# A layer norm, linear attention and FWHT feed-forward kernel: the down product as seven half products, the second weights' sums made earlier and kept in DRAM

## The chip, the cores and the metric

The kernel runs as one program on all 8 NeuronCores of a Trainium2 chip, each core on its own 1024 of the 8192 tokens; the cores don't exchange data. The metric is the device time of the slowest core in microseconds, the median of several runs. The engines of a core are TensorE (PE), VectorE (DVE), ScalarE (ACT), GpSimd (POOL) and SyncE (SP); POOL and SP issue the DMA transfers, each on a queue of its own, and 16 DMA engines move the bytes of both queues.

## The reference

The layer takes x of 4 x 2048 tokens x 2048, and with xn = layernorm(x) gives

```python
s = attention(xn)                      # random-feature attention over heads
up_gate = xn @ W1.T                    # 8192 columns
up_lin = xn @ W3.T
hidden = silu(up_gate) * up_lin
hidden = fwht(hidden)                  # Walsh-Hadamard transform over the 8192, scaled by 1/sqrt(8192)
g = silu(hidden @ W2.T)                # back to 2048 columns
return x + s * g
```

All inputs and outputs are f32. The matmuls are done in bf16 with f32 sums.

## The kernel before

The kernel has an attention stage (to some 439 us in the profile), an up product and a down product. The change leaves the attention stage alone.

**Up product.** The 8192 hidden columns are 64 tiles `a` of 128, in 32 pairs `g`. For one pair the products of 1024 tokens with the columns of W1 (`z` = 0) and W3 (`z` = 1) are made by seven half products in place of eight (Winograd's form of Strassen's scheme): `products()` lists them, `product()` issues the 8 matmuls of one, 128x512 each, with the loaded weights in slots of `W` or sums of them that DVE makes in `weight_sum()`. ScalarE takes snapshots of partial results (`snapshot`) and silu; DVE adds in `output_sum()` and multiplies in `gate()`. A pair gives four gated blocks (`tc` the token half, `h` the tile of the pair). Each is multiplied by a 128x128 Hadamard matrix on TensorE (`hadamard()`, put between products by the table `beside`), and ScalarE copies it back to SBUF (`evict`). That is the FWHT inside a tile of 128. POOL loads the weights ahead, four loads of 1 MB of f32 in a pair, written as 512 KB of bf16, when slots of `W` come free.

**The FWHT across the 64 tiles** has six levels. Four are butterflies on the tiles (sum and difference, `butterfly()`), in DVE's order wherever `from_queue()` puts them: at most six in a pair. The last two levels are made on W2 in place of the activations.

**Down product.** The two levels left are moved to the weights: `quad_in()` and `quad_out()` make the sums and differences of four loaded W2 blocks on DVE (64 quads). `down()` multiplies each with four tiles for each of the eight token tiles: 64 x 8 x 4 matmuls of 128x512. Five tiles of each of three groups of 16 don't fit into SBUF, they are spilled to DRAM (`UD`) by SP and come back into `UF`. After 16 quads eight banks of PSUM are done; ScalarE takes silu, and `finish()` on DVE multiplies by the attention's output (`SD`, kept in DRAM) and adds x; SP stores.

**The seam.** The last two pairs (`LATE`) are interleaved in an order written out by hand, with butterflies on half tiles and the first quads among them, so that the down product can start while the last outputs are made.

DVE's order in one pair is: gate (g-1, 0, 1), weight sums and gate (g-1, 1, 0), butterflies, gate (g, 0, 0), butterflies, output sum (g, 1, 1) of z = 0, the next pair's first weight sums, the other output sums, the gate (g, 1, 1) and second weight sums, butterflies.

Of the kernel before, what the change touches and what calls it, by code (L numbers as in the profile page):

```python
# [8 lines left out]
F32 = mybir.dt.float32  # L9
# [6 lines left out]
DM = 2048  # L16
# [23 lines left out]
NWO = 32  # L40
NUP = NA * 2
NQUAD = 64
RING = 8
N_V, N_WO, N_UP, N_W2 = 24, 32, 48, 176
# [16 lines left out]
NLAST = 4  # L61
LATE = [NPR - 2, NPR - 1]
# [3 lines left out]
FAR = 5  # L66
NHOME = 3 * 16 + 2

def products():  # L70

    order = [(g, z, p) for g in range(NPR - 2) for p in range(7) for z in range(2)]
    order += [(g, z, p) for g in LATE for p in (A11B11, A12B21, S2T2, S1T1, S4B22) for z in range(2)]
    return order + [(g, z, p) for p in (S3T3, A22T4) for g in LATE for z in range(2)]

def outputs():

    order = [(g, tc, h) for g in range(NPR - 2) for tc, h in ((0, 0), (1, 1), (0, 1), (1, 0))]
    order += [(g, 0, h) for g in LATE for h in range(2)]  # L80
    return order + [(g, 1, h) for h in (1, 0) for g in LATE]

def butterflies():

    ready = [[] for _ in range(NA)]
    for a in range(NA):
        for bit in range(4):
# [7 lines left out]
def homes():  # L96

    ready = butterflies()
    first, spare, left = list(range(48)), [48], []
    for group in range(3):  # L100
        phys, free_home = first[:], spare[-1]
        for a in range(group * 16, group * 16 + 16):
            for i, j in ready[a]:
                phys[i], free_home = free_home, phys[i]
        spare.append(free_home)
        left.append(phys[group * 16 + 16 - FAR:group * 16 + 16])
    return first + [49] + left[0] + left[1] + left[2], spare, left

def build_program():  # L110
# [12 lines left out]
    W2 = din("W2Q", [NQUAD, 128, 2048])  # L123
# [14 lines left out]
    UD = nc.dram_tensor("UD", [3 * FAR, 128, TOK], BF16)  # L138
# [6 lines left out]
    HOME, SPARES, LEFT = homes()  # L145
# [17 lines left out]
    d_xr = [sem(f"d_xr{i}") for i in range(8)]  # L163
    d_sr = [sem(f"d_sr{i}") for i in range(4)]
    d_sz = sem("d_sz")
    d_o = [sem(f"d_o{i}") for i in range(8)]
# [11 lines left out]
    d_us, d_ur = [sem(f"d_us{i}") for i in range(3)], [sem(f"d_ur{i}") for i in range(FAR)]  # L178
    s_h, s_he, s_bf = sem("s_h"), sem("s_he"), sem("s_bf")
    s_wl, s_w2, s_dq, s_dn = sem("s_wl"), sem("s_w2"), sem("s_dq"), sem("s_dn")  # L180
# [5 lines left out]
    fctx = contextlib.ExitStack()  # L186
    XNTF = sb("XNTF", [128, NK * TOK], BF16, fctx)
    fctx.close()
    dctx = contextlib.ExitStack()
    W2T = [sb("W2T0", [128, 2048], BF16, dctx)]  # L190
    W2P = sb("W2P", [128, 2048], BF16, dctx)
    W2T += [sb(f"W2T{i}", [128, 2048], BF16, dctx) for i in range(1, 4)]
    SR = [sb(f"SR{i}", [128, 512], BF16, dctx) for i in range(4)]
    XRb = [sb(f"XR{i}", [128, 512], F32, dctx) for i in range(4, 8)]
    dctx.close()
    ctx.enter_context(nc.sbuf_tensor("XNTFhold", [128, NK * TOK], BF16))
# [46 lines left out]
    U = sb("U", [128, NHOME * TOK], BF16, uctx)  # L243
# [5 lines left out]
    SNZ = [sb(f"SNZ{i}", [128, 512], F32, uctx) for i in range(2)]  # L249
    uctx.close()  # L250
    ctx.enter_context(nc.sbuf_tensor("Uhold", [128, NHOME * TOK], BF16))
    UF = [sb(f"UF{i}", [128, TOK], BF16) for i in range(12)]
    XR = [sb(f"XR{i}", [128, 512], F32) for i in range(4)] + XRb
    UF += [sb(f"UF{i}", [128, TOK], BF16) for i in range(12, 15)]
    sb("SNhold", [128, 512], F32)
# [10 lines left out]
    def slot_of(n):  # L266

        if n < N_UP:
            return n % RING
        return (n - N_UP) % 6 if n < N_W2 else (4, 5, 2, 3, 0, 1, 6, 7)[(n - N_W2) % RING]  # L270

    LOADS = [[n for n in range(N_W2 + NQUAD) if slot_of(n) == i] for i in range(RING)]
# [11 lines left out]
    def t_sum(k, g, z):  # L284
# [3 lines left out]
        if k == 4 and g < NPR - 1:  # L288
            return W[:, 14336 + z * 1024:14336 + z * 1024 + 1024]
# [14 lines left out]
    def bank(g, p, z):  # L304

        role = {A12B21: 1, S1T1: 2, S4B22: 2}.get(p, 0)
        if g == NPR - 1 and role == 2:
            return 2 * 2 + z
        return 2 * ((g + role) % 3) + z

    def snap(g, k, z):
# [5 lines left out]
        return SNZ[z] if g == NPR - 1 else SNX[z]  # L317
# [11 lines left out]
    def u_home(a, lo, size):  # L329
        base = HOME[a] * TOK + lo  # L330
        return U[:, base:base + size]

    WB = (2, 3, 0, 1, 4, 5, 6, 7)
    def s_last(tt):

        return wslot(N_W2 + NQUAD - 8 + tt // 4, tt % 4 * 512, 512)

    DB = (4, 5, 0, 1, 2, 3, 6, 7)  # L340
# [26 lines left out]
    def sync_program(sp):  # L367
# [46 lines left out]

        def load_x(o):
            dc, tt = divmod(o, 8)
            sp.dma_start(XR[tt][:, :], bass.AP(XFFN, tt * 128 * DM + dc * 512, [[DM, 128], [1, 512]])
                         ).then_inc(d_xr[tt], 16)

        def load_s(o):  # L420
            dc, tt = divmod(o, 8)
            sp.dma_start(SR[o % 4][:, :], bass.AP(SD, tt * 128 * DM + dc * 512, [[DM, 128], [1, 512]])
                         ).then_inc(d_sr[o % 4], 16)

        for i in range(4):
            sp.wait_ge(d_s[i], 16 * (NWO // 4))
        for group in range(3):
            sp.wait_ge(s_bf, 2 * (WHOLE.index((group * 16 + 7, group * 16 + 15)) + 1))
            for i, home in enumerate(LEFT[group]):
                sp.dma_start(bass.AP(UD, (group * FAR + i) * 128 * TOK, [[TOK, 128], [1, TOK]]),  # L430
                             U[:, home * TOK:home * TOK + TOK]).then_inc(d_us[group], 16)

        def load_far(i):
            for group in range(3):
                sp.dma_start(UF[i * 3 + group][:, :],
                             bass.AP(UD, (group * FAR + i) * 128 * TOK, [[TOK, 128], [1, TOK]])
                             ).then_inc(d_ur[i], 16)

        for group in range(3):
            sp.wait_ge(d_us[group], 16 * FAR)  # L440
        sp.wait_ge(s_pr, MADE[NPR - 1, 1, S4B22])
        for i in range(FAR - 1):
            load_far(i)
        sp.wait_ge(s_pr, NPROD)
        sp.wait_ge(s_gate, NUP)
        load_far(FAR - 1)
        for o in range(8):
            load_x(o)
        for o in range(4):
            load_s(o)  # L450
        for dc in range(4):
            for tt in range(8):
                o = dc * 8 + tt
                sp.wait_ge(s_o, o + 1)
                sp.dma_start(bass.AP(OUT, tt * 128 * DM + dc * 512, [[DM, 128], [1, 512]]),
                             XR[tt][:, :]).then_inc(d_o[tt], 16)
                if o + 4 < 24:
                    load_s(o + 4)
            if dc < 3:
                for tt in range(8):  # L460
                    sp.wait_ge(d_o[tt], 16 * (dc + 1))
                    load_x((dc + 1) * 8 + tt)
            if dc == 2:
# [1027 lines left out]
```

## Time and profile before

| what | value |
|---|---|
| time, median of 3 runs | 1695.12 us (1692.23 to 1695.66) |
| profiled execution: span of the slowest core | 1690.4 us |
| spans of the eight cores | 1683.8 to 1690.4 us |
| TensorE busy | 1646.9 us, 7824 matmuls |
| VectorE busy | 952.1 us |
| ScalarE busy | 460.8 us |
| down product's matmuls (L828) | 2048, 365.2 + 129.7 us busy as the page groups them |
| up product's matmuls (L796) | 3584 |

The time of a run is taken outside the program and is a few microseconds more than the span from the first to the last instruction. Matmuls overlap: one lasts 379 ns, but the next starts sooner, so their spacing, not their length, gives the cost of one. "Busy" counts overlapped time once.

### The profile page before, as it was taken

How to read it: one execution, taken by the hardware profiler on the slowest of the kernel's cores; microseconds unless marked ns; L12 is line 12 of the kernel's file. 1: busy time of each engine (PE TensorE's matmuls, PEld its weight loads, DVE VectorE, ACT ScalarE, POOL GpSimd, SP SyncE).
4: the chain of work that ended last, by engine and by line, in shares of the span. 5: the costliest groups of instructions: out<-in, count | busy, mean ns of one | idle time of the engine just before them, and what ended most of it. 6: DMA issues, size and time to landing. Idle time of an engine off the chain costs nothing.

```text
span 1690.4 us, 24291 instructions; the slowest of 8 cores (1683.8 to 1690.4 us)
## 1 busy us (share of the span) xinstructions
PE 1646.9 (97%) x7824; PEld 759.1 (45%) x7824; DVE 952.1 (56%) x1556; ACT 460.8 (27%) x755; POOL 154.3 (9%) x294
## 2 busy tenths in 40 slices
PE   4999998999999999999999999999999999999998
PEld 2444443544444444444444444444444444444443
DVE  4577886542445646755566654765495453533533
ACT  2666771400133333333333333333310000100101
POOL 3111110001000000000000000000011000000000
PEclk9999999999999999999999999999999999999999
DMA  9787868355545445455446444464499494574711
GB/s 222 167 160 165 191 129 159 61 127 119 107 80 89 86 76 95 85 102 99 76 82 125 76 88 87 83 121 78 74 200 194 83 195 80 123 156 75 169 44 50
DMA packets 77978, 193.59 MB, mean 115 GB/s; under 512 B 17648, under 2 KB 26608, under 8 KB 75808
## 3 DMA queue, kind: packets, MB, share of 16 engines
q0 software_dynamic: 37152, 133.71, 45.5%
q1 hardware_dynamic: 40704, 58.33, 12.5%
q8 instruction: 67, 1.10, 0.3%
q14 instruction: 55, 0.45, 0.1%
HBM read 300.69 MB, written 16.61 MB: 188 GB/s over the span
## 4 chain that ended last, share of the span: by engine, by line
PE 90%; DMA 5%; DVE 3%; SPq 1%; issue 1%; ACT 0%; POOL 0%; DVEq 0%; ACTq 0%; POOLq 0%
PE p L796 45%; PE p L828 26%; PE p L605 6%; PE p L743 5%; DMA BC<-RD 2%; PE p L697 2%; PE p L757 2%; PE p L621 1%; DMA RD<-NM 1%; SPq L389 1%; DMA W<-WKQ 1%; DVE BN L1037 1%; DMA XT<-XATT 1%; DVE NM L1093 1%; PE pt L588 1%
## 5 line engine op out<-in xcount | busy, mean ns | idle before, releaser
L796 PE MATMUL p<-XNTF,W 128*128 128x512 bf16 x2040 | 465.9, 379 | 0.0
L828 PE MATMUL p<-W2T,U 128*128 128x512 bf16 x1568 | 365.2, 379 | 2.3 <-DVE W2T L1279 2.0
L796 PEld LDWEIGHTS p<-XNTF,W 128*128 128x128 bf16 x2040 | 199.6, 98 | 240.6
L828 PEld LDWEIGHTS p<-W2T,U 128*128 128x128 bf16 x1568 | 153.3, 98 | 187.7 <-issue 3.2
L796 PE MATMUL p<-XS,W 128*128 128x512 bf16 x1024 | 236.7, 379 | 0.0
L605 PE MATMUL p<-XNTA,W 128*128 128x512 bf16 x768 | 176.9, 384 | 2.0 <-ACT XNTA L874 1.4
L796 PEld LDWEIGHTS p<-XS,W 128*128 128x128 bf16 x1024 | 100.2, 98 | 120.8
L1278 DVE TENSOR_TENSOR W2T<-W2P 128x1024 bf16<-128x1024 bf16 x64 | 44.3, 692 | 190.9 <-PE p L828 189.1
L1218 DVE TENSOR_TENSOR SNX<-SNX,p 128x512 f32<-128x512 f32 x62 | 42.6, 687 | 172.4 <-PE p L796 170.9
L498 POOL DMA_DIRECT2D W<-W x128 | 67.6, 528 | 743.9 <-PE p L796 674.2
L1010 ACT ACTIVATE SIL<-p 128x512 bf16<-128x512 f32 x32 | 19.1, 597 | 421.7 <-PE p L828 408.2
L828 PE MATMUL p<-W2T,UF 128*128 128x512 bf16 x480 | 129.7, 379 | 0.0
L605 PEld LDWEIGHTS p<-XNTA,W 128*128 128x128 bf16 x768 | 75.2, 99 | 91.9 <-issue 7.1
L1235 DVE TENSOR_TENSOR U<-SIL,p 128x512 bf16<-128x512 bf16 x64 | 43.9, 685 | 119.1 <-PE p L796 119.0
L1211 DVE TENSOR_TENSOR W<-W 128x1024 bf16<-128x1024 bf16 x160 | 104.1, 683 | 1.0 <-PE p L796 1.0
L942 ACT CAST U<-p 128x512 bf16<-128x512 f32 x128 | 75.1, 587 | 88.9 <-PE p L757 88.9
L955 ACT COPY p<-p 128x512 f32<-128x512 f32 x64 | 36.5, 571 | 224.1 <-PE p L796 224.1
L1246 DVE TENSOR_TENSOR U<-U 128x1024 bf16<-128x1024 bf16 (+1 forms) x144 | 90.7, 630 | 12.2 <-ACT U L942 4.4
L1247 DVE TENSOR_TENSOR U<-U 128x1024 bf16<-128x1024 bf16 (+1 forms) x144 | 89.9, 624 | 0.0
L1262 DVE TENSOR_TENSOR W2P<-W 128x1024 bf16<-128x1024 bf16 x128 | 82.7, 687 | 6.2 <-DVE W2T L1279 0.5
L743 PE MATMUL p<-W,MIXT 128*128 128x512 bf16 x384 | 83.0, 379 | 0.0
L828 PEld LDWEIGHTS p<-W2T,UF 128*128 128x128 bf16 x480 | 46.9, 98 | 56.7
(108 smaller groups left out, 1508.5 us busy)
## 6 DMA issues: line engine op xcount, KB each, us to landing
W<-W POOLq DMA_DIRECT2D x128, 512.0 KB, 6.3
W<-W2Q POOLq DMA_DIRECT2D x64, 512.0 KB, 9.8
W<-WKQ POOLq DMA_DIRECT2D x24, 512.0 KB, 9.8
BC<-RD SPq DMA_DIRECT2D x48, 256.0 KB, 5.9
W<-WO POOLq DMA_DIRECT2D x16, 512.0 KB, 9.1
XR<-XFFN SPq DMA_DIRECT2D x32, 256.0 KB, 21.6
OUT<-XR SPq DMA_DIRECT2D x32, 256.0 KB, 4.3
XT<-XFFN POOLq DMA_DIRECT2D x6, 1024.0 KB, 7.1
```

The lines of the kernel that those rows point to most:

```text
L498: g.dma_start(wslot(n, 0, 2048), bass.AP(src, j * 128 * 2048, [[2048, 128], [1, 2048]])).then_inc(d_w[slot_of(n)], 16)
L605: ins = t.matmul(P[2 + u % 2][:, :], wslot(n, k * 128, 128), free(XNTA, c * 4 * DM + k * 128, (DM, 4), (1, 128), row=NK * TOK), start=(k = ...
L743: ins = t.matmul(P[WB[r]][:, :], MIXT[:, m * 1024 + r * 128:m * 1024 + r * 128 + 128], wslot(n, (m % 4) * 512, 512), start=(m == 0), stop= ...
L796: ins = t.matmul(P[b][:, :], w, x_part(p, k), start=(k == 0 and p in (A11B11, S1T1)), stop=(k == 7), skip_group_check=True)
L828: ins = t.matmul(P[DB[tt]][:, :], rows, W2T[i % 4][:, hi * 512:hi * 512 + 512], start=(i % 16 == 0 and hi == 0), stop=(i % 16 == 15 and hi ...
L942: a.copy(u_home(2 * g + h, tc * 512, 512), P[6 + w % 2][:, :]).then_inc(s_he, 1)
L1211: v.tensor_tensor(out, one, two, op=ALU.subtract).then_inc(s_tw, 1)
L1235: v.tensor_tensor(u_home(a, tc * 512, 512), SIL[w % 2][:, :], other[:, :], op=ALU.mult).then_inc(s_gate, 1)
L1246: v.tensor_tensor(U[:, spare * TOK + lo:spare * TOK + lo + size], one, two, op=ALU.add).then_inc(s_bf, 1)
L1247: v.tensor_tensor(two, one, two, op=ALU.subtract).then_inc(s_bf, 1)
L1262: ins = v.tensor_tensor(W2P[:, half:half + 1024], W[:, slot:slot + 1024], W[:, slot + 1024:slot + 2048], op=op)
L1278: v.tensor_tensor(free(W2T[i % 4], 0, (1024, 2), (1, 512), row=2048), lo, up, op=ALU.add)
```

## The change

The down product itself becomes seven half products. The 1024 tokens and the 2048 output columns are each cut into halves, and the 64 tiles into a left half (0 to 31) and a right half (32 to 63), which is a 2x2 by 2x2 block product; Winograd's form needs seven products P1 to P7, each over 32 steps `kp` of 512 tokens x 1024 columns, in the order P5, P3, P1, P6, P7, P4, P2. For that

- all six levels of the butterflies are done on the activations: five in the up product and at its end (`TAKEN` and `REST`, 31 left for after the last pair), the sixth (`top()`) beside P5 and P3;
- DVE makes four sums for each of 32 blocks of W2 (`quad_sums()`), one block in each pair of the up product, from a load of 2 MB by POOL (`load_quads`); SP stores them in DRAM (`TD`, 1 MB of bf16 a pair, `keep_sums`). P5, P6, P7 and P4 load these back ("T"); P3, P1 and P2 load W2 itself as f32 ("B");
- the tiles of the left half are spilled to DRAM (32 tiles) and loaded back in halves (`load_left`);
- DVE makes the differences of activations (`left_difference`, `s3_s2`); ScalarE copies product results out of PSUM (`keep_product`), DVE adds them to later products (`add_kept`), and one of them goes through DRAM (`XD`);
- the written-out order of the last two pairs is dropped; the last Hadamards stand between matmuls of P5.

The diff, without declarations and memory layout:

```diff
-        order = [(g, tc, h) for g in range(NPR - 2) for tc, h in ((0, 0), (1, 1), (0, 1), (1, 0))]
+    return [(g, tc, h) for g in range(NPR) for tc, h in ((0, 0), (1, 1), (0, 1), (1, 0))]
...
+def windows():
+    ready, queue, taken = butterflies(), [], []
+    for g in range(NPR):
+        first, queue = queue[:3], queue[3:]
+        if g > 0:
+            queue = queue + ready[2 * g - 2] + ready[2 * g - 1]
+        second, queue = queue[:2], queue[2:]
+        third, queue = queue[:1], queue[1:]
+        taken.append((first, second, third))
+    return taken, queue + ready[NA - 2] + ready[NA - 1]
...
+    P5, P3, P1, P6, P7, P4, P2 = range(7)
+    WEIGHTS = {P5: ("T", 0), P3: ("B", 3), P1: ("B", 0), P6: ("T", 3), P7: ("T", 1), P4: ("T", 2), P2: ("B", 2)}
+    def unit_done(n):
+        r, u = divmod(n, UNITS)
+        return (s_dq, (UNITS - 1) * r + u + 1) if u < UNITS - 1 else (s_dn, 8 * r + 8)
...
 SP
+        def keep_sums(kp):
+            sp.wait_ge(s_tp, kp + 1)
+            sp.dma_start(bass.AP(TD, ...), free(PB[kp % 2], 0, (1024, 4), (1, 1024), row=4096))
+        for g in range(NPR):
+            done = [...TAKEN[:g]...] + TAKEN[g][0] + TAKEN[g][1]
+            while spilled < 32 and (STORED[spilled][0], STORED[spilled][0] + 16) in done:
+                spill(spilled)
+                spill(spilled + 1)
+                spilled += 2
+            if g == NPR - 2: ... load_left(kp, 1) for the first NFREE
+            if g == NPR - 1: ... load_left(kp, 1) for the next 8
+            keep_sums(g)
 ...
+        for kp in range(32):
+            load_left(kp, 0)
 POOL
+        def load_down(n):
+            r, u = divmod(n - N_W2, UNITS)
+            kind, q = WEIGHTS[r]
+            if kind == "T":
+                src = bass.AP(TD, (q * UNITS + u) * 128 * 2048, [[2048, 128], [1, 2048]])
+            else:
+                src = bass.AP(W2, 2 * u * 128 * 4096 + q * 1024, [[4096, 128], [128 * 4096, 2], [1, 1024]])
+        def load_quads(kp):
+            if kp >= 2:
+                g.wait_ge(d_ts[kp % 2], 16 * (kp // 2))
+            g.dma_start(PB[kp % 2][:, :], bass.AP(W2, kp * 128 * 4096, [[4096, 128], [1, 4096]]))
+        g.wait_ge(s_sx, 1)
+        for i in range(4):
+            g.wait_ge(d_s[i], 16 * (NWO // 4))
+        load_quads(0)
-        for n in range(N_UP + 6, N_W2):
+        for n in range(N_UP + 6, N_W2 + 6):
             ...
             load(n)
+            if h == 0 and z == 1 and pair + 1 < NPREP:
+                load_quads(pair + 1)
...
+        for n in range(N_W2 + 8, N_W2 + 7 * UNITS):
+            g.wait_ge(*unit_done(n - 8 - N_W2))
             load(n)
 PE
+        for r in range(7):
+            for kp in range(8 if r == P5 else 0, 28):
+                ready(r, kp)
+                for b in range(8):
+                    if kp == 0:
+                        bank_free(r, b)
+                    ins = down(r, kp, b)
+                if kp % 2 == 1:
+                    ins.then_inc(s_dq, 1)
+            for kp in range(28, 32):
+                ready(r, kp)
+            for b in range(8):
+                for kp in range(28, 32):
+                    ins = down(r, kp, b)
+                    if b == 7 and kp == 29:
+                        ins.then_inc(s_dq, 1)
+                ins.then_inc(s_dn, 1)
 DVE
+        def quad_sums(kp):
+            part = [PB[kp % 2][:, q * 1024:q * 1024 + 1024] for q in range(4)]
+            v.wait_ge(d_pb[kp % 2], 16 * (kp // 2 + 1))
+            v.tensor_tensor(part[0], part[1], part[0], op=ALU.subtract).then_inc(s_pt, 1)
+            v.tensor_tensor(part[1], part[3], part[1], op=ALU.subtract).then_inc(s_pt, 1)
+            v.wait_ge(s_pt, 3 * kp + 1)
+            v.tensor_tensor(part[3], part[3], part[0], op=ALU.subtract).then_inc(s_pt, 1)
+            v.wait_ge(s_pt, 3 * kp + 3)
+            v.tensor_tensor(part[2], part[2], part[3], op=ALU.subtract).then_inc(s_tp, 1)
-            from_queue(2)
+            for i, j in TAKEN[g][0]:
+                butterfly(i, j)
             gate(g, 0, 0)
-            from_queue(2)
+            for i, j in TAKEN[g][1]:
+                butterfly(i, j)
+            quad_sums(g)
             output_sum(g, 1, 1, 0)
...
-            from_queue(2)
+            for i, j in TAKEN[g][2]:
+                butterfly(i, j)
+        for i, j in REST:
+            butterfly(i, j)
+        for kp in range(32):
+            left_difference(kp)
+            top(kp)
+        for kp in range(32):
+            s3_s2(kp)
+        for o in range(8):
+            add_kept(o)
+        for o in range(8):
+            finish(o)
+        for o in range(8, 16):
+            add_kept(o)
+        for o in range(8, 24):
+            finish(o)
+        for b in range(8):
+            add_kept(24 + b)
+            if b > 0:
+                finish(24 + b - 1)
+        finish(31)
```

## Rows read from the trace of the kernel before

**Rows 1.** The page, busy us of an engine (share of the span), instructions.
```profile
PE 1646.9 (97%) x7824; PEld 759.1 (45%) x7824; DVE 952.1 (56%) x1556; ACT 460.8 (27%) x755; POOL 154.3 (9%) x294
```

**Rows 2.** The cores: span, mean granted clock of TensorE.
```profile
core 7: 1690.4 us, clock 0.996
```

**Rows 3.** The chain of waits in order of time: start us, us, what.
```profile
921.55 8.63 PE p L796 x40
...
946.59 8.63 PE p L796 x40
...
1271.01 414.57 PE p L828 x1920
```

**Rows 4.** TensorE's timeline at the seam: start us, us, [idle before <-releaser].
```profile
1238.39 0.38 PE L757 MATMUL p<-U,H128s 128*128 128x512 bf16 x1 [0.64 <-DVE U L1235]
...
1240.76 1.89 PE L828 MATMUL p<-W2T,U 128*128 128x512 bf16 x8 [0.25 <-DVE U L1247]
...
1271.01 29.30 PE L828 MATMUL p<-W2T,U 128*128 128x512 bf16 x135 [2.04 <-DVE W2T L1279]
```

**Rows 5.** TensorE's timeline in a pair of the up product.
```profile
912.11 0.38 PE L757 MATMUL p<-U,H128s 128*128 128x512 bf16 x1
912.33 5.34 PE L796 MATMUL p<-XNTF,W 128*128 128x512 bf16 x24
```

**Rows 6.** VectorE's timeline in the same pair, which holds six butterflies.
```profile
892.43 0.68 DVE L1246 TENSOR_TENSOR U<-U 128x1024 bf16<-128x1024 bf16 x1
...
893.82 0.69 DVE L1246 TENSOR_TENSOR U<-U 128x1024 bf16<-128x1024 bf16 x1
...
896.41 0.69 DVE L1235 TENSOR_TENSOR U<-SIL,p 128x512 bf16<-128x512 bf16 x1 [1.30 <-PE p L796]
...
905.26 0.69 DVE L1218 TENSOR_TENSOR SNX<-SNX,p 128x512 f32<-128x512 f32 x1 [5.56 <-PE p L796]
905.86 0.69 DVE L1211 TENSOR_TENSOR T1z<-W 128x1024 bf16<-128x1024 bf16 x1
906.47 0.68 DVE L1211 TENSOR_TENSOR W<-W 128x1024 bf16<-128x1024 bf16 x1
...
907.99 0.69 DVE L1235 TENSOR_TENSOR U<-SIL,SNX 128x512 bf16<-128x512 bf16 x1
```

**Rows 7.** DMA queues from 889 to 914.1: packets, MB, share of 16 engines.
```profile
q0 software_dynamic: 568, 2.07, 50.1%
```

**Rows 8.** DMA queues from 1240 to 1270.
```profile
q0 software_dynamic: 1114, 4.08, 75.3%
q1 hardware_dynamic: 1118, 2.04, 26.1%
```

**Rows 9.** DMA from 711 to 721: SP's queue; issues, KB each, us to landing.
```profile
q1 hardware_dynamic: 638, 1.17, 30.6%
...
W<-W POOLq DMA_DIRECT2D x2, 512.0 KB, 7.7
```

**Rows 10.** POOL's timeline, first pair and a later pair: weight loads as issued.
```profile
444.68 0.53 POOL L498 DMA_DIRECT2D W<-W  x1 [4.11 <-DVE W L1211]
446.40 0.53 POOL L498 DMA_DIRECT2D W<-W  x1 [1.19 <-PE p L796]
...
896.85 0.53 POOL L498 DMA_DIRECT2D W<-W  x1 [1.20 <-PE p L796]
```

**Rows 11.** Tile W from 880 to 950: landing of its loads.
```profile
DMA to landing us min/median/max: 5.1/6.7/8.9
```

**Rows 12.** VectorE's timeline in the first pair of the up product.
```profile
455.81 0.68 DVE L1211 TENSOR_TENSOR W<-W 128x1024 bf16<-128x1024 bf16 x1
```

**Rows 13.** All engines' timeline at the end.
```profile
1685.19 0.38 PE L828 MATMUL p<-W2T,U 128*128 128x512 bf16 x1
...
1686.49 0.42 DVE L1296 TENSOR_TENSOR W<-SIL,W 128x512 bf16<-128x512 bf16 x1 [0.43 <-ACT SIL L1010]
1687.09 0.69 DVE L1299 TENSOR_TENSOR XR<-XR,W 128x512 f32<-128x512 f32 x1 [0.17 <-DVE W L1296]
```

More of the change, by code:

```diff
@@ L87, in butterflies @@
     for a in range(NA):
-        for bit in range(4):
+        for bit in range(5):
             size = 2 << bit
@@ L93, in butterflies, with homes, butterfly @@
     return ready
[L96 to L107, printed above, removed]
+def windows():
[8 more added lines that the diff above has]
+    return taken, queue + ready[NA - 2] + ready[NA - 1]
+def homes(taken, rest):
+    where, home, moves = {}, [], {}
+    spare, idle, stored = FIRST + 32, [FIRST + 33 + i for i in range(NU - 33)], []
+    def butterfly(i, j):
+        nonlocal spare
+        moves[i, j] = (where[i], where[j], spare)
+        where[i], spare = spare, where[i]
+        if j - i == 16 and j < 32:
+            stored.extend(((i, where[i]), (j, where[j])))
+    given = 0
+    for g in range(NPR):
+        for i, j in taken[g][0]:
+            butterfly(i, j)
+        for a in (2 * g, 2 * g + 1):
+            if a < 32:
+                where[a] = FIRST + a
+            elif idle:
+                where[a] = idle.pop(0)
+            else:
+                where[a] = stored[given][1]
+                given += 1
+            home.append(where[a])
+        for i, j in taken[g][1] + taken[g][2]:
+            butterfly(i, j)
+    for i, j in rest:
+        butterfly(i, j)
+    return home, moves, stored, given, {a: where[a] for a in range(32, NA)}, spare
 def build_program():
@@ L144, in build_program @@
     SUMS = [(g, tc, h) for g, tc, h in OUTPUTS if h == 1]
-    HOME, SPARES, LEFT = homes()
+    TAKEN, REST = windows()
+    HOME, MOVES, STORED, GIVEN, RIGHT, SPARE = homes(TAKEN, REST)
+    BF_ORDER = [pair for three in TAKEN for some in three for pair in some] + REST
+    FREE_U = [slot for _, slot in STORED[GIVEN:]]
+    LEFT = FREE_U + list(range(0, 8)) + list(range(70, 74)) + list(range(66, 70)) + list(range(8, 12)) + list(range(74, 77))
+    NFREE = len(FREE_U)
+    HANDED = {NA - GIVEN + n: n // 8 for n in range(GIVEN)}
+    D_SLOT, S_SLOT = 12, 77
     NPROD = len(PRODUCTS)
@@ new lines, in sync_program @@
+        spilled = 0
+        for g in range(NPR):
+            done = [pair for three in TAKEN[:g] for some in three for pair in some] + TAKEN[g][0] + TAKEN[g][1]
+            while spilled < 32 and (STORED[spilled][0], STORED[spilled][0] + 16) in done:
+                spill(spilled)
+                spill(spilled + 1)
+                spilled += 2
+            if g == NPR - 2:
+                for m in range(4):
+                    sp.wait_ge(d_us[m], 128)
+                for kp in range(NFREE):
+                    load_left(kp, 1)
+            if g == NPR - 1:
+                sp.wait_ge(s_pr, MADE[g, 1, A12B21])
+                for kp in range(NFREE, NFREE + 8):
+                    load_left(kp, 1)
+            keep_sums(g)
@@ L1297, in finish @@
             v.wait_ge(s_ml, o + 1)
[L1298 to L1305 removed]
+            if o < 24:
+                v.wait_ge(d_xr[o % 3], 16 * (o // 3 + 1))
+            else:
+                v.wait_ge(d_xz, 128)
+            v.tensor_tensor(x, x, s, op=ALU.add).then_inc(s_o, 1)
```

607 lines of the change are left out of this document (303 added, 304 removed).

## The prediction

> **What bounds the kernel now.** I read the page and the cores first, to see which engine and which core set the time; then the chain of waits in order of time, for the stages that the change touches; then the engines' timelines of one pair of the up product and of the last microseconds; last the DMA queues in three windows. The page shows TensorE busy for 97% of the span [rows 1], and the slowest core ran at a granted clock of 0.996, that is at the 2.4 GHz level throughout [rows 2]. In the chain one pair of the up product repeats every 25.03 us (946.59 - 921.55), and from 1271 us the down product is one unbroken piece: 414.57 us for 1920 matmuls, 0.2159 us each [rows 3]. So both stages are bound by the count of matmuls. Only at their seam does TensorE stand still, 0.64 + 0.25 + 2.04 = 2.9 us [rows 4]. I count in the profiled execution, span 1690.4 us; the median of the runs, 1695.12, lies 4.7 us above that span, and I carry the 4.7 over. Less than 0.2%, 3.4 us, can't be told from no change.
>
> **Matmuls removed: -55.3 us.** Before, 64 quads x 8 token tiles x 4 = 2048 matmuls of 128x512. After, seven products x 32 steps x 8 banks = 1792, the same shape. 256 x 0.2159 = 55.3. The new loop changes bank at each matmul, where the old one does at each fourth. A Hadamard matmul placed between two products changes bank twice, and its neighbour starts 0.22 us later [rows 5], so I take nothing for it.
>
> **The seam: -2.9 us.** The hand-written order of the two late pairs goes; the Hadamards left over lie inside P5, 8 and 24 matmuls after its start. P5's first banks need the gate of tile (31,0,0), long made; positions b = 4 and 5 need the gate of (31,1,0), two DVE steps after the last product, and are touched 3.7 us after it. Its first weights and the first 9 left tiles are loaded by then. I take the three gaps as gone; bounds 0 and -2.9.
>
> **VectorE in the up product: 0.** DVE operations of 1024 elements start 0.605 us apart (905.26, 905.86, 906.47), and a butterfly, whose add waits for the one before, takes 1.39 (892.43 to 893.82) [rows 6]. A full pair then costs 16 weight sums, output sums and gates x 0.605 = 9.7, six butterflies 8.3 (six is the most before and after; five levels make more such pairs), and new: four weight-quad sums, two of them behind a wait, 2 x 0.605 + 2 x 0.79 = 2.8. Sum 20.8 of 25.03. Where it is put matters. Three butterflies in place of two ahead of the gate at 896.41 use up its 1.30 of idle; the quad sums fall into the 5.56 ahead of the output sum at 905.26 and leave 2.7 [rows 6]. Behind that sum are queued the next pair's first weight sums, the second output sum and a gate ending at 908.68 (907.99 + 0.69), which a Hadamard takes at 912.11 [rows 5, 6]: 3.4 more. So the cover is some 6 us; whatever is later costs TensorE one for one.
>
> **Transfers in the up product: +4 us (0 to 20).** Now a pair moves four weight loads, 2.07 MB in 50.1% of 25.1 us [rows 7]: 12.6 us of all engines, 3.1 a load (2.9 at the seam: 75.3% of 30 us for 4.08 MB [rows 8]). New in each pair: one quad load of twice a load's bytes, 6.3, and a store of 1 MB. Spills cost 30.6% of 10 us for 1.17 MB [rows 9], 0.69 per 256 KB tile, so the store is 2.7. Sum 21.6 of 25.03: it fits. But the order of butterflies puts the sixteen of level 16 into pairs 19 to 21, and with them 32 spilled tiles (10, 12, 10): 6.9 + 8.3 + 6.9. Those three pairs need 3 x 21.6 + 22.1 = 86.9 us of transfers in 75.1, an overrun of 11.8, or 7.3 at 2.9 a load. What is late is the W load issued at 896.85 [rows 10] for the weight sum at 906.47 [rows 6]; landing takes 6.7 in the middle, 8.9 at most [rows 11], so 2.9 spare and 3.4 behind, 6.3. Left: 1 to 5.5. I take 4. Low end 0 (the SP queue waits and W goes first: among spills W landed nearly as ever, in 7.7 us [rows 9]); high end with the SP queue's price at the seam, 26.1% of 30 us for 2.04 MB [rows 8], 4.0 a store and 1.0 a tile: 25.9 - 6.3 = 20. The quad load also stands ahead of POOL's next waits; they concern weights wanted 20 us later.
>
> **Pair 0: +2 us (0 to 5).** POOL now waits for the last SD store and issues the first quad load ahead of the W loads at 444.68 and 446.40 [rows 10]. Those find a queue with 6.3 us more in it and land near 461, against a use at 455.81 [rows 12] and 3.4 of cover.
>
> **The down product's DVE and DMA: 0.** (a) After the last evict, some 6.6 us into P5, DVE has 31 butterflies, 31 x 1.39 = 43.1, so the first left difference is done near 50; P3 starts at 55.7. Then a difference and a top butterfly a step: 0.42 for 512 elements [rows 13] and 1.21, 1.63 against TensorE's 8 x 0.2159 = 1.73. P3 asks for the last four together, at its step 28, 104.1; DVE, held by P3's own slots until 97, has them near 100.6. Margin 3.5; if gone, one for one. (b) T weights are half the bytes. A B unit (1 MB of f32 into 512 KB) lasts 16 matmuls, 3.45 us. Its slot is free 24.2 us before its use, so P3 and P1's 32 units have 134.7 us, 4.2 each, and P2's 16 have 76, 4.75 each. At 3.1 a load there is no stall, with the 2 MB of XD, the left halves and the last X and S loads beside it. No row shows such loads in 2 KB pieces: low end half a 4 KB piece, a unit of 2.9; high end as much as a 4 KB piece, 6.2. At the seam 1118 plain packets of some 2 KB took 26.1% of 16 x 30 us, 0.11 us each, and q0's 1114 of 4 KB from 8 KB took 0.32 [rows 8]: the price goes with the bytes, so I take 3.3. The Trainium skill (DMA: Bandwidth & Descriptors, Why small descriptors are slow) counts about three fixed cycles per packet beside its 32-byte beats. By that a 2 KB piece would lose under 5%, an estimate of 3.2 a unit, and the sum would stay; by the high end it would be 87 us worse (rival 2).
>
> **The tail: +6.6 us.** Now a bank ends every 1.73 us, and after TensorE's last matmul (1685.19 + 0.38) come a silu, a product and a sum, ending at 1687.78, 2.2 later [rows 13]. After, the last four steps of P2 give a bank every 0.86 us, and DVE has three operations for each: add the kept part, product, sum, 3 x 0.60 = 1.81 (1686.49 to 1687.09 is one step). First bank at T - 6.04; the adds of banks 0 and 1 follow at 0 and 0.86 from there, those from the third on at 2.67 + 1.81 n; bank 7's add at 11.7, its product, behind bank 6's sum, at 13.5, its sum ends at 14.8. That is T + 8.8. Bounds 5 and 8.
>
> **Sum.** -55.3 - 2.9 + 4 + 2 + 6.6 = -45.6: span 1644.8, time 1649.5. With the bounds of its terms 1640 to 1668.
>
> **Rivals.**
> 1. The transfers of pairs 19 to 21 and of those after them stall more than reckoned, or pairs throughout run a little long: 20 to 35 us of the gain go, 1665 to 1685. For it: 86% of the DMA engines' time is planned in every pair. Against it: W lands within 8.9 us.
> 2. The other side: the B units. At 6.2 us P3 and P1 lose 32 x 6.2 - 134.7 = 64 and P2 16 x 6.2 - 76 = 23, together 87: 1736, slower. It eats the whole gain from 48 x - 210.7 = 45.6, x = 5.3 us a unit; at 4.6 it costs 13, 1662. For it: seven products need 112 units in a shorter time, 48 of them as large as a quad's load, in halved pieces. Against it: the packet prices above and eight slots of lead.
> 3. The up product becomes bound by transfers: from 25.03 + 45.6/32 = 26.5 us a pair there is no gain; at 27.5, 79 us are lost, 1728. For 26.5 the new load and store would have to cost 13.9, not 9.0; the dearest row gives 10.3.
> 4. No burst cost and no pair 0 cost: 1643.
>
> **Chances.** The forecast with its own range, 1640 to 1665, rival 4's 0.14 inside it, 0.74; rival 1 0.14; rival 2 short of its decision 0.03, beyond it 0.04; rival 3 0.02; the rest, faster than 1640, 0.03. The range takes in rival 1's lower half: 1640 to 1676. Slower: rivals 2 and 3, 0.06; same 0.02; faster 0.92.
>
> **What would show it.** TensorE's count of down matmuls 1792, 0.216 apart; pairs at 25.03, except between 914 and 1040 us, where TensorE waits, if at all, on a DVE that waits for W; a gap in the first pair; no wait on W in P3, P1 and P2; DVE's three operations per bank after TensorE's end. Wrong it would be made by W waits in every pair, or by TensorE waiting for B weights.

## The result: slightly slower, and the profile after

The changed kernel takes 1710.84 us (median of 14 runs) beside 1696.85 for the kernel before (14 runs of the same session). The ratio is 1.0054, 95% interval 1.0036 to 1.0072; runs in which one die was held at a lower clock are left out of it, and of the ratios below. I had forecast 1649.5 and put 0.06 on slower; range and sign were both missed.

The page of the slowest core, in the columns of [rows 1]:

```profile
PE 1604.2 (94%) x7568; PEld 735.2 (43%) x7568; DVE 991.9 (58%) x1644; ACT 475.7 (28%) x779; POOL 204.7 (12%) x374
```

The 256 matmuls are gone (7568 for 7824), and TensorE is busy 42.7 us less. But it is idle more, and its granted clock, 0.996 before [rows 2], is lower on every core:

```profile
core 3: 1706.2 us, clock 0.982
...
core 6: 1687.8 us, clock 0.987
```

What TensorE waited for in the up and the down product (us in total, times, longest):

```profile
PE p L898 <- DVE DT L1394: 25.4, 5, 10.5
PE p L957 <- DMA W<-W2U: 15.7, 7, 4.1
PE p L957 <- DVE XA L1460: 2.7, 1, 2.7
PE p L935 <- DVE SNX L1377: 0.9, 1, 0.9
```

L898 is the Hadamard, L1394 the gate ahead of it, L957 `down()`, L1460 `add_kept()`. TensorE's timeline gives the places:

```profile
470.75 0.59 PE L898 MATMUL p<-DT,H128s 128*128 128x512 bf16 x1 [4.09 <-DVE DT L1394]
...
1011.91 0.58 PE L898 MATMUL p<-DT,H128s 128*128 128x512 bf16 x1 [10.48 <-DVE DT L1394]
...
1048.12 0.59 PE L898 MATMUL p<-DT,H128s 128*128 128x512 bf16 x1 [9.17 <-DVE DT L1394]
...
1681.39 8.68 PE L957 MATMUL p<-W,DT 128*128 128x512 bf16 x32 [4.11 <-DMA W<-W2U]
```

Three places: the first pairs, the pairs of the spill burst, and P2. (The 2.7 for `add_kept()` lies at 1559, in P4.) The chain of waits lets the losses be read off, since a pair of the up product is a grid of 25.04 us:

```profile
610.12 8.63 PE p L935 x40
...
960.64 8.63 PE p L935 x40
988.56 20.79 DMA W<-W
1023.52 22.03 DMA W<-W
...
1060.06 8.63 PE p L935 x40
...
1260.35 8.63 PE p L935 x40
```

From 960.64 to 1060.06 three pairs take 99.4 us in place of 75.1; from 1060.06 to 1260.35 eight take 200.3, as they should. In the chain the place of TensorE's matmuls is taken by a weight load of 21 and one of 22 us, where loads landed in 5.1 to 8.9 before [rows 11]. The windows (busy us, then the granted clock, the DMA engines' busy share and GB/s at the end of the line) show both sides of it:

```profile
895.00:920.00 25.00, 25.00 (x118) 11.37 (x116) 20.10 (x33) 8.05 (x15) 2.64 (x5) 1.00 1.03 174
920.00:945.00 25.00, 25.00 (x118) 11.31 (x116) 20.09 (x33) 8.05 (x15) 2.64 (x5) 1.00 1.03 198
945.00:970.00 25.00, 25.00 (x118) 11.32 (x117) 19.87 (x34) 8.05 (x15) 2.11 (x4) 1.00 1.03 208
...
995.00:1020.00 25.00, 14.52 (x59) 6.04 (x58) 11.11 (x19) 3.53 (x8) 1.59 (x3) 0.80 1.06 219
...
1045.00:1070.00 25.00, 21.88 (x90) 9.54 (x91) 19.86 (x32) 7.76 (x14) 3.17 (x6) 0.84 0.94 148
```

An ordinary pair (first line) keeps the DMA engines busy throughout, share 1.03. That share isn't a ceiling: the next two lines, with the first spills in them, have 1.03 again, but 198 and 208 GB/s in place of 174, and TensorE was busy all the time. So an ordinary pair stands near what the engines can move, not at it. Behind each wait of some 10 us the granted clock falls: 0.80 and 0.84 are means of a window spent partly at the 2.4 and partly at the 1.2 GHz level. The queues in that ordinary pair, beside [rows 7]:

```profile
q0 software_dynamic: 737, 3.29, 85.8%
q1 hardware_dynamic: 528, 1.05, 16.7%
```

VectorE in the burst is not busy, it waits for the weights:

```profile
1004.87 0.69 DVE L1370 TENSOR_TENSOR T1z<-W 128x1024 bf16<-128x1024 bf16 x1 [9.76 <-DMA W<-W]
...
1009.51 0.69 DVE L1370 TENSOR_TENSOR W<-W 128x1024 bf16<-128x1024 bf16 x1 [3.95 <-DMA W<-W]
```

POOL's order adds to it. A quad load waits until the store of the sums that last used its buffer has landed; that store stands behind the spills in SP's queue, and two weight loads stand behind the quad load:

```profile
1014.16 0.53 POOL L625 DMA_DIRECT2D PB<-W2U  x1 [25.07 <-DMA TD<-PB]
...
1045.20 0.53 POOL L625 DMA_DIRECT2D PB<-W2U  x1 [21.15 <-DMA TD<-PB]
```

The two loads that landed so late were issued at 988.56 and 1023.52: the first before POOL's first stand, among spills that had 58.6% of the engines' time from 970 to 995, the second right behind what that stand had held up.

P2's B units shared the DMA engines with the chain of outputs, and landed late. Queues and landings from 1615 to 1640:

```profile
q0 software_dynamic: 1425, 2.75, 70.1%
q1 hardware_dynamic: 1420, 1.93, 33.5%
...
W<-W2U POOLq DMA_DIRECT2D x8, 512.0 KB, 32.4
```

The tail, on VectorE, in place of [rows 13]; TensorE's last matmul ended at 1690.07:

```profile
1687.98 0.69 DVE L1476 TENSOR_TENSOR XR<-XR,SR 128x512 f32<-128x512 f32 x1 [1.56 <-DMA XR<-XFFN]
1688.59 1.28 DVE L1460 TENSOR_TENSOR XB<-XB,p 128x512 f32<-128x512 f32 x2
...
1702.81 0.69 DVE L1476 TENSOR_TENSOR XA<-XA,DT 128x512 f32<-128x512 f32 x1 [0.17 <-DVE DT L1470]
```

`add_kept(24)` was ready with its bank, but stood behind `finish(23)`, which waited for its X.

**The budget of the miss**, forecast span 1644.8 against 1706.2: TensorE came to the attention's output product 3.9 us later on this core than on the one profiled before (360.01 against 356.07; no edit touches that stage); the first pairs 10.1 (610.12 - 596.08 of before, less those 3.9) against my 2; the burst's pairs 24.3 against 4; the down product 1690.07 - 1277.89 = 412.2 against 1792 x 0.2159 = 386.9, 25.3 against 0 (18.4 of it waits, the rest the lower clock: 0.94 from 1555 to 1615); from TensorE's end to the span's 16.1 against 8.8 + 2.6. That is 3.9 + 8.1 + 20.3 + 25.3 + 4.7 = 62.3 of 61.4.

### The profile page after: what moved, and what is told of

Read it like the earlier page. It is cut to its first block, busy times and chain, and to the rows that moved or that the text cites. A ratio compares the mean times of both kernels' runs of the same rounds, so it can differ in the third digit from the quotient of the medians.

```text
span 1706.2 us, 24471 instructions; the slowest of 8 cores (1687.8 to 1706.2 us)
## 1 busy us (share of the span) xinstructions
PE 1604.2 (94%) x7568; PEld 735.2 (43%) x7568; DVE 991.9 (58%) x1644; ACT 475.7 (28%) x779; POOL 204.7 (12%) x374
## 4 chain that ended last, share of the span: by engine, by line
PE 71%; DMA 18%; DVE 4%; SPq 3%; issue 2%; ACT 1%; POOL 0%; DVEq 0%; ACTq 0%; POOLq 0%
PE p L935 42%; PE p L957 13%; PE p L746 5%; PE p L884 5%; DMA XR<-XFFN 5%; DMA W<-W 4%; DMA OUT<-XR 4%; DMA BC<-RD 2%; PE p L898 2%; PE p L838 2%; PE p L762 1%; DMA RD<-NM 1%; SPq L551 1%; SPq L463 1%; DVE BN L1198 1%
## 5 line engine op out<-in xcount | busy, mean ns | idle before, releaser
L957 PE MATMUL p<-W,DT 128*128 128x512 bf16 x1792 | 393.5, 382 | 18.5 <-DMA W<-W2U 15.7
L957 PEld LDWEIGHTS p<-W,DT 128*128 128x128 bf16 x1792 | 175.8, 98 | 235.8 <-issue 29.8
L1403 DVE TENSOR_TENSOR DT<-DT 128x1024 bf16<-128x1024 bf16 x160 | 110.3, 689 | 18.8 <-ACT DT L1107 9.0
L1404 DVE TENSOR_TENSOR DT<-DT 128x1024 bf16<-128x1024 bf16 x160 | 109.4, 684 | 0.0
L1107 ACT CAST DT<-p 128x512 bf16<-128x512 f32 x128 | 75.0, 586 | 89.1 <-PE p L898 89.1
L1476 DVE TENSOR_TENSOR XR<-XR,SR 128x512 f32<-128x512 f32 x24 | 16.6, 692 | 142.7 <-DMA XR<-XFFN 141.8
L1394 DVE TENSOR_TENSOR DT<-SIL,p 128x512 bf16<-128x512 bf16 x64 | 43.9, 686 | 92.8 <-PE p L935 92.8
L898 PE MATMUL p<-DT,H128s 128*128 128x512 bf16 x128 | 49.1, 384 | 25.4 <-DVE DT L1394 25.4
L762 PE MATMUL p<-W,XNTA 128*128 128x512 bf16 x256 | 63.9, 398 | 5.7 <-DVE VT L1263 5.7
L1342 DVE TENSOR_TENSOR STG<-p,BOB 128x512 bf16<-128x512 f32 x32 | 22.1, 691 | 75.7 <-PE p L884 65.2
L1135 ACT ACTIVATE SIL<-SNY 128x512 bf16<-128x512 f32 x32 | 20.2, 630 | 150.6 <-DVE SNY L1377 150.6
## 6 DMA issues: line engine op xcount, KB each, us to landing
TD<-PB SPq DMA_DIRECT2D x32, 1024.0 KB, 18.4
```

The costliest lines, as they stand in the source:

```text
L762: ins = t.matmul(P[2 + gs % 2][:, :], XNTA[:, tt * DM + k * 128:tt * DM + k * 128 + 128], wslot(n, (k % 4) * 512, 512), start=(k == 0), st ...
L898: t.matmul(P[6 + w % 2][:, :], H128[:, :], u_home(a, tc * 512, 512), start=True, stop=True).then_inc(s_h, 1)
L957: return t.matmul(P[DB[b]][:, :], stationary(r, kp, b // 2), w, start=(kp == 0 and r in (P5, P1, P2)), stop=(kp == 31), skip_group_check=True)
L1107: a.copy(u_home(2 * g + h, tc * 512, 512), P[6 + w % 2][:, :]).then_inc(s_he, 1)
L1403: v.tensor_tensor(slot_ap(new, 0, TOK), one, two, op=ALU.add).then_inc(s_bf, 1)
L1404: v.tensor_tensor(two, one, two, op=ALU.subtract).then_inc(s_bf, 1)
```

## The experiments

My theory from this profile: the DMA engines are full, in every pair of the up product and again in P2, so each extra transfer costs TensorE time. The rivals: a burst of spills in one queue's order, with POOL's loads held up behind a late store; half blocks in 2 KB pieces that are dear in themselves (rival 2); the place of a few late loads. Waits below are those of the slowest core's profile.

**e1_spread.** The spills are spread: four tiles each in pairs 19 and 20, then three a pair.

```diff
-            while spilled < 32 and (STORED[spilled][0], ...) in done:
-                spill(spilled)
-                spill(spilled + 1)
-                spilled += 2
+            while spilled < min(32, 4 * max(0, g - 18), 3 * g - 52) and (...) in done:
+                spill(spilled)
+                spilled += 1
```

> The changed kernel with its 32 spills spread: four tiles each in pairs 19 and 20, then three a pair, in place of 10, 12 and 10 in pairs 19 to 21. Same bytes. The burst theory (these pairs ask for more transfers than the engines carry) expects TensorE's waits on DVE around pairs 20 to 22, 10.5 and 9.2 us in the changed kernel's profile, to fall below 3 us together, the time to fall by 18 to 24 us with the clock that those waits cost. The rival, that every pair is short of transfers already (the DMA share is 1.03 in ordinary pairs), expects as much waiting as before, only in more places: less than 6 us gained.

Measured: 8.24 at 977, 0.27 and 5.54 at 1105 and 1136, 14.1 in all for 19.65. But the 8.24 is another wait. Before it VectorE's gate stands idle for 10.40 us, until a spill (`UD<-DT`) has landed: its tile goes into a slot that a spilled tile leaves, and it waits for all eight spills of that slot's group, which now go out later. The waits for late weights fell to 5.8. So the edit mends more of the burst than the sum shows, and makes a wait of its own; neither theory came out as expected. By the rule above two of its four runs remain, 1685.15 and 1687.50 beside 1693.82 for the kernel before, too few for a ratio.

**e1b_sums_first.** SP stores a pair's sums before that pair's spills.

```diff
         for g in range(NPR):
+            if g < NPR - 1:
+                keep_sums(g)
             while spilled < 32 and (...) in done:
```

> The changed kernel with one order changed on SP: in each pair the store of the weight sums goes ahead of the spills; the spills stay in pairs 19 to 21. The order theory (POOL stands 25 and 21 us at its wait for the stored sums, because that store lies behind the spills in SP's queue, and holds the next weight loads behind it) expects TensorE's 19.7 us of waiting around pairs 20 to 22 to fall below 8 us. The burst theory expects 14 us or more to stay, since the bytes asked for in these pairs are the same.

Measured: 12.66 at 983, then 0.78, 2.01 and 0.85: 16.3 in all; ratio to the kernel before 1.0005 (0.9995 to 1.0014). That sum, too, holds two things. The 12.66 is the gate again: it stands idle for 14.25 us, until a spill has landed, since the spills now go behind the store. The waits for late weights fell to 3.6 from 19.65, though POOL still stands up to 16.4 us at a store. So this run doesn't refute the theory of the order, as its sum of 16.3 would suggest. The time is some 0.5% under the changed kernel's, more than these waits explain; I leave that open.

**e2_quads_later.** Each quad load, its sums and their store move one pair later, so the first one stands behind the first pair's weight loads.

```diff
-        load_quads(0)
...
-            if h == 0 and z == 1 and pair + 1 < NPREP:
-                load_quads(pair + 1)
+            if h == 0 and z == 1:
+                load_quads(pair)
```

> The changed kernel with the quad sums one pair later: the first quad load is issued behind the first pair's weight loads, the sums of block kp are made in pair kp+1, the last block's after the last gate. My reason for the first pairs' loss (the quad load stands ahead of the weight loads, 0.95 + 4.09 + 0.68 + 0.97 us of TensorE's waits) expects these waits to fall below 1 us and 6 to 8 us off the time. The rival, that the first pairs are short of transfers whatever the order, expects 3 us or more of waits to stay.

Measured: no wait in the first pairs; 8.91 and 11.82 at the burst; 17.6 for B units. Ratio 1.0039 (1.0013 to 1.0066). The reason for the first pairs is shown: the quad load ahead of the W loads. The time fell by less than the 6 to 8 us expected, as the other waits grew by 1.1 and 1.9.

**e3_last_loads.** The last eight X and S loads are issued after output 21, not 15.

```diff
-            if o == 15:
+            if o == 21:
```

> The changed kernel with the last eight X and S loads (3 MB, SP's queue) issued after the store of output 21 in place of after output 15. The contention theory (in P2 the weight loads share the engines with these loads, and SP's stores stand behind their issue) expects TensorE's waits for W in P2, 15.7 us, to fall below 6, DVE to reach the last adds before TensorE ends so that the tail after the last matmul falls from 13.4 to about 9, together 12 to 18 us off. The piece theory (rival 2 of the prediction: these loads in 2 KB pieces are too dear by themselves) expects the 15.7 to stay within 4 us.

Measured: the waits for B units stay, 15.4; the tail from TensorE's end to the last DVE instruction falls from 13.4 to 9.1. Ratio 0.9985 (0.9972 to 0.9998). So those loads make the long tail, by holding up the chain of outputs behind them, but alone don't make P2's waits. My expectation for P2 fell. The 2.7 us of `add_kept` is gone as well, but not by this edit, I think: in the changed kernel it lies at 1559, and these loads are issued from 1603.5 on; e4_all has the edit and 2.3 of that wait.

**e4_all.** e1_spread, e2_quads_later and e3_last_loads together.

> The edits of e1_spread, e2_quads_later and e3_last_loads together. If the three losses are separate (first pairs 6.7 us, about 5 of the 19.65 at pairs 20 to 22, about 4 of the tail), the time is 1693 to 1698, a gain of some 12 to 16 us on the changed kernel, and it is level with the kernel before. If the waits only move because all of the up product's transfers are at the limit, the first pairs' 6.7 us come back later and the time is 1702 to 1710.

Measured: ratio 1.0017 (0.9995 to 1.0040), 1699.88. The first pairs' waits are gone, but B units now cost 23.1 and the spills' pairs 15.3. 9.36 of the latter, at 969, is the gate's wait for a spill again (10.84 on VectorE). Part of what was won came back later, which one common limit would explain, but so would e1_spread's own wait.

**e8_one_row.** From pair 16 on the sums are made, but one row of one of them is stored.

```diff
+            if kp >= 16:
+                sp.dma_start(bass.AP(TD, ..., [[1024, 1], [1, 1024]]), PB[kp % 2][0:1, 0:1024])
+                return
...
-                src = bass.AP(TD, (q * UNITS + u) * 128 * 2048, ...)
+                src = bass.AP(TD, (q * UNITS + u % 8) * 128 * 2048, ...)
```

> From pair 16 on the four sums of a pair of second weights are made but only one row of one of them is stored (1 MB less in a pair, and the down product reads the first half's sums twice, so the output is not the reference's). If the spills hurt because an ordinary pair already fills the DMA engines, TensorE's waits at pairs 20 to 22 fall from 19.65 us to under 5 and the busy share in an ordinary pair from 1.03 to under 0.9. If the spills or the new work's order on an engine make them by themselves, at least 12 us stay.

Measured: 1671.37 (one run, beside 1694.84 for the kernel before), and the waits at the burst are all gone, with every spill still made. The windows, the second in the burst:

```profile
895.00:920.00 25.00, 25.00 (x118) 11.31 (x116) 20.10 (x33) 8.05 (x15) 2.64 (x5) 1.00 0.74 131
...
985.00:1010.00 25.00, 25.00 (x118) 11.35 (x116) 19.90 (x34) 7.97 (x14) 2.11 (x4) 1.00 1.02 202
```

The queues of 895 to 920, the same stretch as above:

```profile
q0 software_dynamic: 746, 3.25, 73.3%
```

So it is the stores beside the spills: the share of an ordinary pair falls from 1.03 to 0.74, and then the spills fit in. The VectorE work of the sums is still there (20.10 us), so it isn't that. What stays open is how much of it is bytes and how much order, for with the store POOL's stand at it goes too: 7.73 us at most, in place of 25.07. The windows show something more of the share: taking 1.05 MB of stores away frees 0.29 of 25 us, 7.3 us, though their own queue had only 16.7%, 4.2. The other 3.1 lie in q0, whose 3.29 MB cost 21.5 us beside the stores and 3.25 MB cost 18.3 without. The Trainium skill (DMA: Bandwidth & Descriptors, Queues, rings and completion order) says that an engine takes turns between its queues, a packet at a time; with that the trace agrees, as the time in which q0's packets are under way grows by what is put between them. So a busy share holds waiting as well as work, and may pass 1 with room left.

**e5_no_xs.** Of X and S for outputs 8 to 31 one row of 128 is loaded.

```diff
+            n = 128 if o < 8 else 1
-            sp.dma_start(to[:, :], bass.AP(XFFN, ..., [[DM, 128], [1, 512]])
+            sp.dma_start(to[0:n, :], bass.AP(XFFN, ..., [[DM, n], [1, 512]])
```

> Leaves out 127 of the 128 rows of each load of X and of the attention's sum S for outputs 8 to 31 (9.4 MB of transfers in products 7, P4 and P2), so the output of those is not the reference's. If P2's waits for its half blocks come from sharing the DMA engines with the outputs' chain, TensorE's waits for W2U (15.7 us) fall under 4 us and P2's blocks land about every 3.0 us. If a block in 2 KB pieces is itself too dear, over 10 us of them stay.

Measured: 1668.35 (one run, beside 1694.84), no wait for a B unit at all, against 15.7. The pieces are as they were; the company is gone.

**e6_whole_rows.** P2 reads its B units from a copy of the weights with whole rows.

```diff
+            elif r == P2:
+                src, dst = bass.AP(W2B, u * 128 * 2048, [[2048, 128], [1, 2048]]), wslot(n, 0, 2048)
```

> P2 reads its half blocks from a copy of the second weights laid out so that a partition's 2048 values lie in one row (8 KB read, 4 KB written, in one piece in place of two). If the pieces are what is dear, the waits for these blocks (15.7 us) fall under 5 us. If the transfers beside them are, they stay at 11 to 18 us.

Measured: 0.5 us of waits for B units, against 15.7. Queues from 1600 to 1650:

```profile
q0 software_dynamic: 1703, 6.17, 70.6%
q1 hardware_dynamic: 2692, 3.77, 29.0%
```

6.17 MB in 35.3 us of all engines, 5.7 us a MB; the 2 KB pieces took 17.5 us for 2.75 MB, 6.4 a MB, at about the same share of q0 and with about as much beside them (75 against 77 GB/s of SP's). So both theories hold a part: the company takes a third of the engines, and the pieces are 11% dearer in it. P2 stood so near its limit that either alone removes the wait. The Trainium skill (DMA: Bandwidth & Descriptors, Why small descriptors are slow) gave my estimate of under 5% for 2 KB pieces. The measured 11%, with writes of 2 against 4 KB and reads of 4 against 8, decides; it counts turns given to the other queue as well.

Yet the time is only 1691.84 (one run). TensorE ended at 1655.3 and VectorE 32 us later, for the chain of outputs became the bound. SP's timeline (start, us that the issue itself took):

```profile
1595.12 0.72 SPq L546 DMA_DIRECT2D XA<-XFFN  x1
...
1609.80 3.50 SPq L546 DMA_DIRECT2D XA<-XFFN  x1
...
1638.20 4.17 SPq L552 DMA_DIRECT2D DT<-SD  x1
1642.47 2.50 SPq L558 DMA_DIRECT2D OUT<-XR  x1
```

The sixteen last loads took SP 47 us to issue, from 1602 on 3.5 to 5.2 us each; the next store and the X loads behind it stood still meanwhile.

**e7_early_x.** X and S of outputs 10 to 23 get tiles of their own in slots dead after P7, and are loaded when P7 ends.

```diff
+        sp.wait_ge(s_dn, 40)
+        for o in range(10, 24):
+            load_x(o)
+            if o >= 12:
+                load_s(o)
         for o in range(8, 24):
             store(o)
```

> X and S of outputs 10 to 23 get tiles of their own (slots dead after P7) and are loaded at once when P7 ends, in place of three and four rotating tiles. If the chain of outputs (load, add, store, one behind the other on SP) is what is late at the end, the tail from TensorE's end to the last DVE instruction falls from 13.4 to about 9 us. If P2's waits (15.7 us) come from the total of transfers in P4 and P2 rather than from their place, at least 10 us of them stay; if from the place, under 6.

Measured: ratio 0.9941 (0.9922 to 0.9961), 1685.64. Tail 8.8, the forecast's own size; 12.3 us of waits for B units stay. So it is rather the total of transfers that makes those than their place.

**e9_rows_x.** e7_early_x, and whole rows for the B units of P3, P1 and P2.

> e7_early_x and whole rows of 8 KB for the half blocks of P3, P1 and P2. If P2 was held by what a block takes of the shared DMA engines, and the outputs' chain only then came to bound (35 us from TensorE's end to the last DVE instruction in e6_whole_rows), TensorE waits under 2 us for half blocks, the tail is about 9 us and the time is 1670 to 1680, faster than the kernel before. If the chain of outputs is bound by the DMA engines anyway, the tail stays over 20 us and the time at 1688 or more.

Measured: ratio 0.9913 (0.9898 to 0.9928), 1677.98. TensorE's waits:

```profile
PE p L919 <- DVE DT L1415: 20.3, 3, 8.2
PE p L978 <- DMA W<-W2B: 3.4, 1, 3.4
PE p L978 <- DVE XA L1481: 2.2, 2, 2.0
```

Faster than before, as expected, but with 3.4 us for half blocks, not under 2. The tail is 14.3, not 9: the last X and S loads are late again (VectorE waits 5.37 us for one of S). What is left is the up product.

**e10_all.** e9_rows_x with e1_spread and e2_quads_later.

> e9_rows_x with the edits of e1_spread and e2_quads_later. If the first pairs' waits (6.7 us) and a third of those at pairs 20 to 22 are losses of their own, 8 to 14 us less than e9_rows_x: 1658 to 1670. If they only move, the same as e9_rows_x.

Measured: ratio 1.0019 (0.9995 to 1.0044), 1699.32: a clear miss, 21 us slower than e9_rows_x. The up product kept 21.2 us of waits (six, the spread ones later), and a new wait came up in P3:

```profile
PE p L919 <- DVE DT L1415: 21.2, 6, 9.0
PE p L978 <- DVE DT L1447: 13.7, 2, 13.0
PE p L978 <- DVE XA L1481: 6.7, 2, 5.1
PE p L978 <- ACT XA L1183: 3.2, 1, 3.2
```

L1447 is `left_difference()`, which needs the left halves from DRAM. The work moved later fell into the seam, where they are loaded: SP needed 62.8 us to issue the last 32 of them, against 37.9 for the last 47 in e9_rows_x. The 9.0, at 963, is the gate's wait for a spill that e1_spread brought (9.85 on VectorE); the other five, 12.2 together, lie from 1043 to 1234, so in part the wait for weights only moved.

**e12_early_quads.** e9_rows_x; three quads are read, summed and stored during the attention's output product, where the share was 0.60, and pairs 0, 20 and 21 have none.

```diff
+    EARLY = 3
+    QUAD_AT = [None] * EARLY + [g for g in range(1, NPR) if g not in (20, 21)]
...
+            if q in (9, 18, 27):
+                quad_sums(q // 9 - 1)
...
-            quad_sums(g)
+            if g in QUAD_AT:
+                quad_sums(QUAD_AT.index(g))
```

> e9_rows_x, with three pairs of second weights read, summed and stored during the attention's output product (where the DMA engines are busy 0.60 of the time) and with no such work in pairs 0, 20 and 21 of the up product. If the up product's losses are transfers beyond what the DMA engines can carry, the first pairs' waits go and those at pairs 20 to 22 fall from about 15 to under 6 us with the clock staying at 1.00: 1655 to 1665 in all. If taking three pairs' work away does not help, or the early pairs hold up the output product by as much, the time stays at 1674 or more.

Measured: ratio 0.9778 (0.9753 to 0.9803), 1655.60 (median of 6). TensorE's waits in the up and the down product, all of them:

```profile
PE p L989 <- DVE XA L1494: 2.7, 3, 2.2
PE p L989 <- DMA W<-W2B: 2.3, 1, 2.3
PE p L930 <- DVE DT L1439: 1.7, 1, 1.7
```

and three windows: the output product, and two of the burst:

```profile
330.00:440.00 110.00, 110.00 (x523) 50.98 (x522) 41.11 (x57) 5.18 (x9) 10.05 (x19) 1.00 0.86 172
...
965.00:990.00 25.00, 23.65 (x110) 10.79 (x111) 18.30 (x31) 7.97 (x14) 1.58 (x3) 1.00 1.04 225
990.00:1015.00 25.00, 25.00 (x118) 11.32 (x116) 21.71 (x36) 8.61 (x15) 3.17 (x6) 1.00 1.03 196
```

The output product carries the three quads without a wait at a share of 0.86; the burst's waits go from 15.2 (8.23 + 6.93 in e9_rows_x) to 1.7, the clock stays at 1.00, at 225 GB/s and a share of 1.04. This edit, too, takes bytes and POOL's stands away together (0.7 us of them are left). This is the best version: 2.2% faster than the kernel before, with the same 1792 matmuls, at the price of a rearranged copy of the second weights as a further input. Its tail is 13.0, so the last loads still cost some 4 us (an estimate, against e7_early_x's 8.8).

## Why the prediction was wrong, step by step

- **Matmuls, -55.3: right.** 1792 of them, 0.216 apart wherever TensorE doesn't wait.
- **The seam, -2.9: right.** Matmuls and Hadamards follow without a gap from 1254.80 to beyond 1283.50.
- **VectorE in the up product, 0: right.** 20.10 us busy in a pair, I had 20.8; where it was late, it waited for weights.
- **Transfers in the up product, +4: the step that failed.** "Sum 21.6 of 25.03: it fits" held for an ordinary pair, which ran at 25.04, though its packets were under way for 25.6 us (0.858 + 0.167 of 25). What failed is the term for the three pairs with spills: 86.9 us of transfers, an overrun of 11.8, of which 6.3 are covered. From 960.64 to 1060.06 the engines moved 20.15 MB in 99.4 us, 203 GB/s. Three pairs with the 32 spills are 21 MB (as written), 103 us at that rate, by my estimate. The W loads took 20.8 and 22.0 us to land, where I had 8.9 as the most and, for the low end, W going first. So 24.3 were lost, 4.7 of it behind the waits at the lower clock, which was no term at all. I had taken a queue's busy share as work that can be added; but it isn't a fixed price (q0 had 18.3 us for 3.25 MB without stores beside it, 21.5 for 3.29 with), and it was not that the rows were idle ones: [rows 9] come from a stretch with a share of 0.97, [rows 8] from one with 1.02. Part of the loss may be POOL's stands at the store, which I had set aside as "weights wanted 20 us later"; bytes and order aren't parted by any run. Rival 1 named the loss, at 20 to 35 us, with 0.14.
- **Pair 0, +2: too small.** 10.1, the mechanism as stated (e2_quads_later); 6.7 of it waits, the rest clock (0.94 from 440 to 500).
- **The down product's DMA, 0: the second step that failed, in P2.** P3 and P1 went as reckoned, without a wait. In P2 I counted 16 x 3.3 against 76 us and set the X, S and stores "beside it" without a price. From 1615 to 1640 a unit took 0.524 MB / 2.75 MB x 25 = 4.8 us of time, for a third of the engines worked for the other queue, and TensorE takes one in 3.45. So 4.75 a unit was no margin. The price itself, 17.5 us for 2.75 MB, is 3.3 a unit, just what I took: the step that failed is "beside it", not the price. Rival 2's price was far off (5.3 to decide), its place was right.
- **The tail, +6.6: too small by 4.7.** VectorE's 1.80 us per bank was right, and e7_early_x shows the whole step right at 8.8; what was missing is that `finish(23)` stands ahead of `add_kept(24)` on VectorE and depended on an SP queue that was held up.
- **The range and the chances.** Added up, the bounds of my terms give 1642 to 1673, not 1640 to 1668; the result lies outside both. I set the failures as rivals apart from each other. They share a cause, transfers that meet on the same DMA engines, and came together: 8.1 + 20.3 + 25.3 + 4.7 is more than the whole gain of 45.6.

## What to carry to other kernels

A change that trades matmuls for transfers is to be costed against what the DMA engines still have free, stage by stage, and with all queues at once: here a stage planned at 0.86 ran without a wait by itself, and lost 24 us where 8.4 MB of spills came on top in three pairs. A busy share near 1 doesn't say how much more would fit; compare the GB/s of stretches that ran without a wait. Changing the order or spreading the spills took much of the waits for weights away here and brought others, so look at what each wait is for before judging such a run by their sum. What helped the time most was moving work to a stage with a low share (e12_early_quads) and making the same bytes cheaper (e6_whole_rows, e9_rows_x). When a stage is relieved, look at once for what was waiting behind it: e4_all, e6_whole_rows and e10_all gave back half of a gain or more that way.

## What the runs showed of the hardware

- A busy share of the DMA engines of about 1 isn't a ceiling: with TensorE never waiting, it was 1.03 at 174, 198 and 208 GB/s in the up product, and 1.02 at 259 from 1275 to 1331, where other loads run.
- Shares of two queues don't add up from their separate prices: 18.3 us for 3.25 MB alone, 21.5 for 3.29 MB with 1.05 MB of stores beside it.
- Issuing a transfer isn't a fixed cost for SP: 0.3 to 0.7 us as a rule, 3.5 to 5.2 in e6_whole_rows, where such loads landed after some 30 us, and the engine's later work waits.
- A wait of TensorE of about 10 us costs more than itself: the granted clock of the 25 us around it was 0.80 to 0.84, and 4.7 us went on top of 19.65.
